# An order of its own for each engine in the attention steps of a two-layer cross-attention kernel

**Profile.** The page is one execution under the profiler, slowest core; times in us unless marked ns, Lnnn a source line. Parts: engine busy times, 40 slices in busy tenths (PEclk is TensorE's granted clock), DMA queues, the critical chain, the costliest instruction groups (busy, mean ns, idle before and its releaser), DMA issues. The chain is left out here.

```text
span 1503.3 us, 24019 instructions
## 1 busy us (share of the span) xinstructions
PE 1321.4 (88%) x7318; PEld 864.4 (57%) x7343; DVE 1040.9 (69%) x2025; ACT 863.0 (57%) x2748; POOL 741.9 (49%) x856
## 2 busy tenths in 40 slices
PE   4879889889898878998898898998988778899998
PEld 3556566666666547776666665666656444444443
DVE  5767778677786746666476766767756657778676
ACT  3566766667667641113566566565655336675784
POOL 2678888788787735633455454454543500004000
PEclk8979999999999989999899999999989989999999
DMA  8010000000000030000000000000003035566892
GB/s 308 1 56 1 1 0 1 1 1 1 2 0 0 1 108 29 1 7 1 29 1 0 0 1 1 1 0 1 0 0 112 1 150 236 230 244 266 311 362 110
DMA packets 31005, 96.93 MB, mean 64 GB/s; under 512 B 3140, under 2 KB 4292, under 8 KB 26820
## 3 DMA queue, kind: packets, MB, share of 16 engines
q1 hardware_dynamic: 29904, 95.65, 16.8%
q10 hardware_dynamic: 1012, 0.17, 0.1%
HBM read 58.06 MB, written 37.75 MB: 64 GB/s over the span
## 5 line engine op out<-in xcount | busy, mean ns | idle before, releaser
L545 POOL TENSOR_TENSOR soft<-soft,rec 128x512 f32<-128x512 f32 x256 | 268.5, 1049 | 0.0
L686 ACT ACTIVATE soft<-ps,nmax 128x154 f32<-128x154 f32 x512 | 192.5, 390 | 98.4 <-DVE nmax L894 95.6
L686 ACT ACTIVATE soft<-soft,nmax 128x154 f32<-128x154 f32 x512 | 210.1, 416 | 49.2 <-DVE nmax L894 49.1
L550 POOL TENSOR_TENSOR soft<-soft,mask_add 128x616 f32<-128x616 f32 x128 | 182.7, 1428 | 105.7 <-DVE soft L883 104.9
L543 POOL TENSOR_TENSOR pn_rem<-soft,rec 128x104 f32<-128x104 f32 x256 | 98.3, 384 | 242.7 <-DVE rec L902 242.3
L701 ACT ACTIVATE pT<-ps 128x512 f32<-128x512 f32 x168 | 100.5, 598 | 191.8 <-PE ps L1284 112.8
L1284 PE MATMUL ps<-ident,soft 128*128 128x128 f32 x1024 | 164.2, 286 | 0.0
L537 POOL TENSOR_TENSOR X<-X,bo_row 128x512 f32<-128x512 f32 (+1 forms) x96 | 121.4, 1281 | 31.4 <-DVE bo_row L829 19.2
L1284 PEld LDWEIGHTS ps<-ident,soft 128*128 128x128 f32 x1024 | 129.3, 149 | 11.0 <-issue 0.3
L1134 PE MATMUL ps<-ident,xn 128*128 128x128 f32 x384 | 67.8, 318 | 72.8 <-DVE xt_lo L864 31.3
L883 DVE TENSOR_SCALAR soft<-ps 128x616 f32<-128x616 f32 x128 | 101.4, 792 | 38.0 <-PE ps L1145 37.6
(11 more groups left out here) (243 smaller groups left out, 3159.7 us busy)
## 6 DMA issues: line engine op xcount, KB each, us to landing
h_spill<-hx SPq DMA_DIRECT2D x56, 512.0 KB, 2.7
xq_t<-h_spill SPq DMA_DIRECT2D x16, 1024.0 KB, 6.5
raw<-h_spill SPq DMA_DIRECT2D x12, 1024.0 KB, 7.6
out<-X SPq DMA_DIRECT2D x7, 1024.0 KB, 6.1
X<-x_in SPq DMA_DIRECT2D x1, 4096.0 KB, 22.9
raw<-w SPq DMA_DIRECT2D x4, 1024.0 KB, 8.1
pT<-WkT SPq DMA_DIRECT2D x2, 1024.0 KB, 7.8
X<-x_in SPq DMA_DIRECT2D x2, 1024.0 KB, 13.9
```

Of the source, the lines that this page charges most:

```text
L545: pool.tensor_tensor(pr[:, slot, :, 0:P], pr[:, slot, :, 0:P], r.broadcast_to([P, HPG, P]), ALU.mult).then_inc(pn_done, 1)
L550: pool.tensor_tensor(pr[:, slot, :, :], pr[:, slot, :, :], mask_add[:, b, None, :].broadcast_to([P, HPG, KEYS]), ALU.add).then_inc(masked, 1)
L686: i = act.activation(pr[:, k % PR_BUFS, h, :], src, ACT.Exp, bias=nmax[:, k % 2, h:h + 1], accum_out=rsum[:, k % PR_BUFS, h:h + 1])
```

**Starting point.**

| | us |
|---|---|
| median of 3 runs (1501.39 to 1509.23) | 1507.31 |
| the profiled execution's own time | 1505.17 |
| span of its profile | 1503.3 |
| PE busy in the span | 1321.4 (88%) |
| DVE busy | 1040.9 (69%) |
| ACT busy | 863.0 (57%) |
| POOL busy | 741.9 (49%) |

**Task.**

```python
x = x + tanh(g_xattn[0]) * L0_xattn(layernorm(x), ctx, mask)  # clip(q k^T), + mask, softmax, @ v, @ Wo
x = x + tanh(g_ffn[0]) * (layernorm(x) @ W[idx] + b[idx])
x = x + tanh(g_xattn[1]) * L1_xattn(layernorm(x), ctx)        # softmax(q k^T * scale), @ v, @ Wo
x = x + tanh(g_ffn[1]) * L1_ffn(x)                            # quantised: w1, relu, w2
```

**Modification.** The one table per layer becomes four, one per engine, read slot by slot; + marks work for the next step, - work of the step before. T has lag 4 in place of 3, and its place before or behind the products is written slot by slot. ACT copies T (C) ahead of its exponentials (E) in a slot; XT is spread over more slots; the units that ACT copies are others. The helpers compute the same bank uses and semaphore counts from the new tables, and `units` of each engine walks its own table.

```diff
-LAG_T = 3
-WINDOWS = (
-    {0: [("Q", 2)], 2: [("Q", 3)], 3: [("PV", 3)], 5: [("WO", 0)], 6: [("WO", 1)], 7: [("WO", 2)],
-     8: [("PV", 0), ("WO", 3)], 9: [("XT", 0), ("XT", 1)], 10: [("XT", 2)], 11: [("XT", 3)], 12: [("PV", 1)],
-     13: [("Q", 0)], 14: [("Q", 1)], 15: [("PV", 2)]},
...
-STATS_AT = ((0, 1, 3, 5), (1, 1, 1, 2))
-NORMALISED_AT = ((6, 7, 8, 8), (4, 5, 5, 7))
-PRE_ADD_AT = ((8, 9, 10, 14), (8, 8, 11, 15))
-EVENTS_EARLY = ((5, 6, 7, 8), (5, 7, 8))
-PT_ON_ACT = ((0, 2, 3, 4, 5, 6, 7, 8, 11, 12, 13, 14, 15), (2, 3, 4, 6, 7, 8, 11, 14))
-REST_ON_ACT = ((0,), (0, 3))
+ORDERS = ({"PE": ("S T PV2- | S T Q2 | S T | S T Q3 | S T PV3- | S XT0+ T | S WO0- T WO1- | S T WO2- XT1+ | S T "
+                  "PV0 | S T WO3- | S T | S T XT2+ XT3+ | S T PV1 | S T Q0+ | S T | S T Q1+"),
+           "ACT": ("C E PV2- | C E | C E | C Q2 Q3 E | C PV3- XT0+ E | C E | C XT1+ E | C E | C E | C E | PV0 C E "
+                   "| C XT2+ XT3+ E | C PV1 E | C E | Q0+ C E | C Q1+ E"),
+           "DVE": ("R B0 M K B1 C | R B2 M K C | R B3 A Q1 M K C | R N0 N1 PV2- M K N2 N3 C | R M K C Q2 | R Q3 M "
+                   "K C | R PV3- M K XT0+ C | R M K C | R WO0- WO1- M K C | WO2- R M K C | R XT1+ M K C | R M K C "
+                   "| PV0 R WO3- M K XT2+ C | R M K C | R XT3+ M K C | R PV1 M K Q0+ C"),
+           "POOL": ("U ADD | U ADD | D U ADD | U ADD | U ADD | U ADD | P0 U ADD | P1 U ADD | P2 U ADD | P3 U ADD | "
+                    "U ADD | U ADD | U ADD | U ADD | U ADD | U ADD")},
+          {"PE": ("S T PV2- | S T Q2 | S T | S T Q3 PV3- | S T XT0+ | S T WO0- WO1- WO2- | S T XT1+ WO3- | S T | S "
+                  "XT2+ T PV0 | S T | S T | S T XT3+ | S T PV1 | S T Q0+ | S T | S T Q1+"),
+           "ACT": ("C E PV2- | C E Q2 | C E | C E Q3 PV3- | C E XT0+ | C XT1+ E | C E | C E | C XT2+ E PV0 | C E | "
+                   "C E | C XT3+ E | C E | C PV1 E Q0+ | C E | C Q1+ E"),
+           "DVE": ("C B0 R B1 M B2 | C Q1 R M | C B3 A PV2- N0 R M | N1 C N2 R Q2 M | C N3 R Q3 M | C PV3- R M "
+                   "XT0+ WO0- | WO1- C WO2- R M | C XT1+ R WO3- M | C R M XT2+ | C R M | C R M | C R M | C PV0 R M "
+                   "| XT3+ C R M | C R M | C PV1 Q0+ R M"),
+           "POOL": ("U | U | D U | U | P0 U | P1 U | U | P2 U | U F | U | U | U | U | U | P3 U | U")})
+LAGS = ({"S": 0, "T": 4, "E": 1, "M": 2, "R": 4, "CA": 4, "CD": 5, "U": 4, "K": 1, "ADD": 1},
+        {"S": 0, "T": 4, "E": 0, "M": 0, "R": 2, "CA": 4, "CD": 5, "U": 2})
+PT_ON_ACT = ((4, 6, 7, 8, 9, 10, 11, 12, 13, 14, 15), (0, 3, 8, 9, 10, 11, 12, 13, 14))
+REST_ON_ACT = ((1, 2, 3), (0, 1, 2, 3))
...
+def live(kind, u):
+    return (u >= 0 or kind != "first") and (u < 0 or kind != "end")
...
+        def window(l, kind, engine):
+            return [(k, name, i, so) for k, slot in enumerate(SLOTS[l][kind][engine]) for name, i, so in [*slot, ("-", None, 0)]]
...
+                for k, name, i, _ in window(l, kind, "POOL"):
+                    u = k - LAGS[l].get(name, 0)
+                    if name == "U" and live(kind, u):
+                        normalise(unit0 + u, u % PR_BUFS)
+                    elif name == "ADD" and live(kind, u):
+                        add_mask(b[0 if u < 0 else 1], unit0 + u, u % PR_BUFS)
...
+                for k, name, i, so in window(l, kind, "ACT"):
+                    u = k - LAGS[l].get(name, 0)
+                    if name == "E":
+                        if live(kind, u):
+                            exps(l, unit0, u, kind != "first")
+                    elif name == "C":
+                        copy_pT(l, unit0, a, kind, k - LAGS[l]["CA"])
...
+                for k, name, i, so in window(l, kind, "DVE"):
+                    u = k - LAGS[l].get(name, 0)
+                    if name == "K":
+                        if live(kind, u):
+                            clamps(unit0, u, kind != "first")
+                    elif name == "M":
+                        if live(kind, u):
+                            maxima(l, unit0, u)
+                    elif name == "R":
+                        if live(kind, u):
+                            reciprocals(l, unit0, u)
+                    elif name == "C":
+                        copy_pT(l, unit0, a, kind, k - LAGS[l]["CD"])
...
+                    if name == "T":
+                        if live(kind, u):
+                            pe.wait_ge(pn_done, unit0 + (u + 1 + CREDIT))
+                            pe.wait_ge(ptm_out, unit0 + (u + CREDIT))
```

**Predicted.** TensorE was taken to set the pace of both attention layers. From 1507 us, 38 us of XT waits and 7 us of copy waits go and about 8 us return: 1470 us, with 1446 to 1496 us to hold 8 times in 10.

**Effect.** Run time went down by 3.8%.

The kernel takes 1446.63 us (median of 4 runs, 1446.15 to 1451.27) against 1508.27 us before, measured beside it: a ratio of 0.9622 with a 95% interval of 0.9598 to 0.9646. It is faster by 61.6 us where 37 were forecast, 0.6 us inside the low edge of the range.

The account below looks back on a forecast made before the run.

Parts of the forecast that it names:

- TensorE sets the pace of both layers, and its waits lie on the path: Both attention layers: TensorE busy 62.99 of 70 us and 54.69 of 60 us; all waits that go lie on the path.
- The largest loss is the wait of XT for its bank, about 54 us: Slots 9 to 11, both attention layers: each XT transpose waits for VectorE's low-half readout two products before; 54 us estimated.
- 70 per cent of it goes: Spreading XT over slots 5 to 11 (4 to 11 in the second layer) removes 38 us of its waits.
- Half of the copy waits, 7 us, go: Probability transposes wait 15 us in the run for ScalarE's copy out of their single bank; 7 us of it goes.
- The 8 us that were set aside for new waits: About 8 us come back as new waits at other places, for GpSimd above all.
- The new place of T and of ScalarE's copy gain a few us of their own: Copy ahead of the slot's exponentials, T one slot more behind the scores; the only related gain sized: 7 us of copy waits.
- The way to a slower kernel, T coming late by 0.3 us in each of 256 units: GpSimd or VectorE's copies come late: 77 us back against 45 gained, 1539 us; chance 0.10 of slower by over 0.5%.

**Why the time fell by 62 us and not by 37.**

The main cause: TensorE no longer waits ahead of XT (the transposes of the next tokens) for a free bank, and the low clock that followed some of these waits is gone with them. XT's waits for its bank fell from 55.9 to 6.3 us over the whole run. In twelve whole steps, six of each layer, TensorE idled 35.0 us less and was busy 27.7 us less; those 62.7 us cover the whole gain, 61.6 us by the medians. In the same steps the idle time ahead of the value products also went, from 9.3 to 0.2 us, while that ahead of T (the transposes of the probabilities) rose from 18.0 to 27.1 us. The place of XT is not enough for the gain: with XT spread alone in the kernel before it took 1565.2 us. And taking one part out of the kernel after, be it the places of XT, the place of T or that of ScalarE's copy, made it slower than the kernel before, with 1546.9, 1641.2 and 1726.5 us.

- *TensorE sets the pace of both layers, and its waits lie on the path*: right. It went from 62.99 to 66.97 us busy in a window of 70 us, and the kernel took the gain in full. But the forecast counted every XT wait that goes as time won, and by itself it was not, as the run with XT spread alone shows below.
- *The largest loss is the wait of XT for its bank, about 54 us*: right in place and size, 55.9 us measured, some 50 of them inside the two layers. Not each of the four transposes of a step waited, as the forecast has it, but two: the first for the low half of a value product and the third for that of the first XT, five times each in 280 us of steps of some 61 us. *70 per cent of it goes* was too low: 49.6 us of it went, 89 per cent, against 38 forecast.
- *Half of the copy waits, 7 us, go*: wrong. T's waits rose: for ScalarE's copy from 15.7 to 19.8 us, for VectorE's from 4.0 to 16.8 us, for GpSimd from 14.1 to 14.7 us. The 8 us that were set aside for new waits are too few for these 17.5 us, and the forecast looked for them at GpSimd, which hardly moved. That the value products would no longer wait was in no term.
- *No term for the clock* is the step that made the sum too small. Before, the granted clock fell to 0.50 behind an XT wait of 1.64 us, and four transposes of T took 1.06 us where they take 0.60 at full clock. It fell so in nine of the twelve steps, each of which had two such waits. With ten idle transposes put into these waits the kernel before took 1490.4 us in place of 1506.1: about 16 us is what the clock was worth. The steps of the kernel before agree: the one of the first layer without a fall took 60.2 us and the five with one 61.4 to 61.5 us; in the second layer the two without took 59.0 and 59.4 us and the four with one 60.7 to 63.1 us. By estimate from these lengths that is some 17 us in twelve steps. The rest of the busy time that went, 11 to 12 us, is not attributed.
- *The new place of T and of ScalarE's copy gain a few us of their own*: wrong in kind. The spread is no gain without them. With XT spread alone in the old order (and the layer norm moved ahead for it) the bank waits went too (to 7.8 us), but T's waits grew from 33.8 to 113.5 us and the kernel took 1565.2 us. Of T's waits 64.8 us were then for GpSimd's multiplication, in place of 14.1, and 37.1 us of these stood where XT had waited before: this fits the reading that the old XT waits had covered time that GpSimd needs. That the new lag gives this time back is argued and not shown. With XT, the last output product and the readouts of the first value product put back into their old slots in the new order, the kernel took 1546.9 us: the new lag, place of T and copies gain nothing in those slots.
- *The way to a slower kernel, T coming late by 0.3 us in each of 256 units*: T's waits rose by 17.5 us over the whole run, not by the 77 us of that sum, but the slower kernel is near. With ScalarE's copy behind its exponentials the kernel took 1726.5 us, and T waited 239 us for these copies (129.2 + 109.9). With T behind the products it took 1641.2 us. In the first layer VectorE's clamp then waited 165.0 us for T in place of 4.3 us, and TensorE waited 114.6 us, in place of 6.4, for the readouts that stand behind the clamp. The second layer, which has no clamp, also lost 52.5 us against the kernel after; why is open.

That the time lies in the range at all is luck in part: 1446.6 us is 0.6 us from its edge, the clock had no term, and T's new waits took back some of what XT and the clock gave beyond the forecast.

VectorE is idle while such a clamp waits. The Trainium skill, "PSUM — Partial Sum Buffer", section "Engine vs sequencer instructions", says that the queues of ScalarE, VectorE and GpSimd are strictly first in, first out. The run with T behind the products agrees, with its 165.0 us of idle time.

What stays open: the lag of four slots was not tried alone, since the slots of the value products depend on it. Nor were the new assignment of copies to ScalarE and VectorE and the new orders of VectorE and GpSimd. The run with XT put back also moved the last output product and some readouts, so its 100 us above the kernel after are not all XT's: in its second layer XT waited only 9.4 us for its bank, yet that layer took 61.3 us more than in the kernel after.

**What to carry to other kernels.**

When a wait on the bottleneck engine is to go, ask which other chain used that time: here, taking it away alone moved 48 us of bank waits into 80 us of waits elsewhere, and it was a gain only together with the new treatment of the probability transposes, of which their place and that of the copy ahead of the exponentials proved to be needed. Count the clock with the wait: in nine steps of twelve an idle of some 1.6 us on TensorE cost its own length and a stretch at half clock behind it. In a fixed order per engine, put first what another engine's next buffer hangs on; here that was the copy before the exponentials and, in most slots, the transposes before the long products.

**What the runs showed of the hardware that was not expected.**

The granted clock went to 0.50, the lower of its two levels (1.2 of 2.4 GHz), behind some waits of about 1.6 us in a stream that is some 90% busy: behind the one that ended at 269.29 us, but not behind the next of 1.58 us, which ended at 274.72 us. Idle transposes that compute nothing, ten of them (1.31 us in the trace) in each of two waits a step, kept it at 1.00 behind these waits in the steady steps and made the kernel before 15.7 us faster. The Trainium skill, "TensorE: Matmul & The Clock Gate", section "A second HAM failure mode: psum-queue depth-cycling", describes a kernel that cycles through PSUM banks and whose matmul engine idles briefly between groups, so that the clock swings between the two levels. The trace before agrees, with 0.50 at 270 to 272 us and 1.00 at 273 us; after the change both windows of six whole steps read 1.00.
